# Reciprocal deviations of the norms of three output pieces: ScalarE instead of GpSimd

## The chip, the cores and the metric

The kernel runs on all 8 cores of one Trainium2 chip, the same program on each. Every core takes one row of the batch (1024 tokens of 128 channels) and all the weights; the cores exchange nothing. The time of a run is that of its slowest core, in microseconds of the device.

## The reference

One transformer layer, in fp32, for x of shape (8, 1024, 128):

```python
x = x + layernorm(attention(layernorm(x)))
x = x + layernorm(ffn(layernorm(x)))

def layernorm(x):                      # no gain, no bias
    return (x - mean(x)) / sqrt(var(x) + 1e-5)

# attention: 16 heads of 8 channels with rotary q and k, all causal; 6 plain softmax heads,
# 4 with scores 1 / (1e-6 + hyperbolic distance(q, k)), 6 on normalized q and k; then y @ proj_w.T + proj_b
# ffn: relu(x @ Wq1.T + b1) @ Wq2.T + b2, with Wq1, Wq2 rounded to -1, 0, 1
```

Each token thus passes four norms. The first one is taken ahead of attention (a0 and a1 in the kernel). The other three, after the projection, ahead of the ffn and after the ffn, are what the change is about.

## The kernel before

The text names the engines TensorE (PE in the profile), VectorE (DVE), ScalarE (ACT), GpSimd (POOL) and SyncE (SP). The work is cut into stages. A single list, ORDER, written out by hand, gives the order of all stages (lines 171 to 188); every engine walks this list from its start to its end and issues, for each stage, the instructions that are its own. So an engine's queue is in the order of the list, and an instruction that waits for a semaphore holds up everything behind it on its engine. Stages of one name are taken in rising number: the second `proj` of the list is that of piece 1.

Most of the list is attention: `fill` and `pv` are the scores and weighted sums of the plain heads, and the names with `h_` those of the hyperbolic ones, whose last step on ScalarE is `h_exp` (line 830). After that the 1024 tokens are closed in four pieces of 4, 2, 1 and 1 blocks of 128 tokens (PIECES: 0, 1, 2, 3). Piece 0 is closed while attention still runs. Pieces 1, 2 and 3 make the kernel's tail. For a piece, the stages are:

- `oev`, `ot`, `yT`: the attention sums are taken from PSUM, transposed and divided, and transposed again. The copy of `yT` out of PSUM is ScalarE's for pieces 1 to 3 (line 879), VectorE's for piece 0.
- `proj`: projection on TensorE (line 728). VectorE adds the bias (line 1163), takes the statistics of the norm (946) and the mean and variance from them, which the text calls the aggregate (950).
- `c_mid`: VectorE scales (line 955), adds to x (1176) and takes the statistics of the second norm. `c_norm`: it scales by them.
- `cT`: transpose; the copy is ScalarE's for pieces 1 to 3 (line 879).
- `f1`: first matrix of the ffn (line 741); bias and relu on ScalarE for pieces 1 to 3 (line 887). Piece 1 has two `f1` stages of two instructions, pieces 2 and 3 one each of four.
- `f2`: second matrix (line 750); VectorE adds the bias and takes the statistics of the third norm.
- `c_out`: VectorE scales and adds to x; SyncE stores the piece.

Results that TensorE leaves for these stages lie in two PSUM banks (psM), which the stages use in turn: a stage's matmuls start only when the one before the last has been copied out.

Between the aggregate and the scaling of each norm stands the reciprocal deviation, 1/sqrt(var + eps), one column for each block of a piece. GpSimd computes it by two instructions, an add (line 1227) and a power of -0.5 (line 1229), in `inverse_deviation`, which it runs at the stages `proj`, `c_mid` and `f2`. VectorE's scaling waits for the semaphore `ln_rstd`.

The end of ORDER, from the last steps of attention, is

```
h_cosh h_pv pv h_pv pv h_lnd h_inv oev_h oev fill*2 h_lnd ot ot_h yT pv*2 oev h_inv h_exp*2 proj h_pv oev_h ot ot_h yT
oev c_mid h_pv oev_h ot ot_h c_norm proj yT cT proj c_mid*2 f1 c_norm*2 f1 f2 cT*2 c_out*2 f1*2 f2*2 c_out*2
```

Here the first `yT` and `proj` are those of piece 1. On ScalarE, the only table load is the one at its start, of a set that holds Exp and Ln.

Of the kernel before, what the change touches and what calls it, by code (L numbers as in the profile page):

```python
# [10 lines left out]
ACT = mybir.ActivationFunctionType  # L11
# [53 lines left out]
def span(step):  # L65

    c, s = STEPS[step]
    t0 = max(HALF * c, P * s)
    return t0, HALF * (c + 1) - t0, P * s >= HALF * c
# [11 lines left out]
F1_UNITS = [[("f1", p, k, HALF // (P * n)) for k in range(0, FB, HALF // (P * n))] for p, (_, n) in enumerate(PIECES)]  # L81


LAST_GROUP = ROUNDS[-1][0]


def sums(g, c):
    if g not in (LAST_GROUP, HYP_GROUP):
        return [(g, HB * c, HB)]
    return [(g, first, n) for first, n in PIECES if first // HB == c]  # L90
# [92 lines left out]
h_inv h_exp max0 h_ln h_exp max0 h_root max0 h_pv max0*7 fill hs max0 ot h_ln fill hv pv*2 max0*4 fill max0*2 h_root  # L183
yT m_split0 pv fill*2 mts0 proj h_cosh pv*2 h_cosh h_pv fill*2 pv fill*2 h_lnd oev c_mid pv fill*2 hs*2 h_inv hs fill
c_norm h_lnd fill hv pv cT fill h_pv ot f1 h_inv h_ln*2 hv f1*2 h_exp f1 h_root*2 pv*2 fill*2 h_cosh f2 h_exp fill*2
h_cosh h_pv pv h_pv pv h_lnd h_inv oev_h oev fill*2 h_lnd ot ot_h yT pv*2 oev h_inv h_exp*2 proj h_pv oev_h ot ot_h yT
oev c_mid h_pv oev_h ot ot_h c_norm proj yT cT proj c_mid*2 f1 c_norm*2 f1 f2 cT*2 c_out*2 f1*2 f2*2 c_out*2
"""

# [58 lines left out]
def build(nc, x, wqkv, wproj, bproj, curv, w1, b1, w2, b2, consts, out):  # L248
    with ExitStack() as ctx:
        def sb(name, shape, dt=F32):  # L250
            return ctx.enter_context(nc.sbuf_tensor(name, shape, dt))
# [4 lines left out]
        def sem(name):  # L256
            return ctx.enter_context(nc.semaphore(name))
# [35 lines left out]
        epsln = sb("epsln", [P, HB])  # L293
# [40 lines left out]
        oev = sb("oev", [P, 2, HALF])  # L334
# [13 lines left out]
        LN_BLOCKS = dict(zip(LN, [(0, HB), (HB, HB)] + PIECES))  # L348
        st6, mv, vare, rstd = ({x: sb(f"{name}_{x}", [P, LN_BLOCKS[x][1]] + w) for x in LN}
                               for name, w in (("st6", [6]), ("mv", [2]), ("vare", []), ("rstd", [])))  # L350
# [38 lines left out]
        ln_stats, ln_aggr, ln_vare, ln_rstd, ln_out = (  # L389
            {x: sem(f"{name}_{x}") for x in LN} for name in ("ln_stats", "ln_aggr", "ln_vare", "ln_rstd", "ln_out"))  # L390
# [33 lines left out]
        h_cosh = sem("h_cosh")  # L424
        h_dist = {where: sem(f"h_dist_{where}") for where in ("pool", "vector")}
        h_lnd = sem("h_lnd")
# [55 lines left out]
        def reached(e, s, n):  # L482
            if n > 0:
                e.wait_ge(s, n)
# [9 lines left out]
        def computed(e, u):  # L494
            e.wait_ge(misc_full, UNIT_AT[u] + 1)
# [7 lines left out]
        def freed(u):  # L503
            return misc_free[UNIT_AT[u] % 2]
# [284 lines left out]
        def _(e):  # L789
# [4 lines left out]
            e.wait_ge(first_in, 3 * 16)  # L794
            nc.scalar.activation(identb, ident, ACT.Identity).then_inc(identb_set, 1)

            def ordinary(n, hr):
                w = span(POSITIONS[n][1])[1]
                i = S_AT[n, hr]
                e.wait_ge(s_full, i + 1)  # L800
                reached(e, pv_done, n - PR + 1)
                nc.scalar.activation(Pt[:, n % PR, hr[0]:hr[1], 0:w], scores_of(i, hr[1] - hr[0], w), ACT.Exp  # L802
                                     ).then_inc(s_free[i % 2], 1)
# [27 lines left out]

            def stage(u):
                what = u[0]
                if what == "xT":
                    computed(e, u)
                    nc.scalar.activation(xT[:, HALF * u[1]:HALF * u[1] + HALF], misc(u), ACT.Identity).then_inc(freed(u), 1)
# [43 lines left out]
                if what == "f1" and u[1] > 0:  # L880
# [5 lines left out]
                    for k in range(nk):  # L886
                        last = nc.scalar.activation(hT[:, k0 + k, cols(p)], misc(u)[:, w * k:w * k + w], ACT.Relu,
                                                    bias=b1_sb[:, k0 + k:k0 + k + 1])
                    last.then_inc(freed(u), 1)
                if what == "hm_root":  # L890
                    c = u[1]
# [4 lines left out]
                if what == "hm_dist":  # L896
                    c = u[1]
                    e.wait_ge(hm_w, c + 1)
                    nc.scalar.activation(hm[:, c, 3], hm[:, c, 3], ACT.Ln, bias=1.0).then_inc(hm_cosh, 1)
                if what == "hm_split":  # L900
                    c = u[1]
# [317 lines left out]
        def _(e):  # L1219
# [4 lines left out]
            def inverse_deviation(x, m):  # L1224
                nb = LN_BLOCKS[x][1]
                e.wait_ge(ln_aggr[x], nb * (m + 1))
                nc.gpsimd.tensor_tensor(vare[x][:, :], mv[x][:, :, 1], epsln[:, 0:nb], ALU.add).then_inc(ln_vare[x], 1)  # L1227
                e.wait_ge(ln_vare[x], m + 1)
                nc.gpsimd.tensor_tensor(rstd[x][:, :], vare[x][:, :], mhalf[:, 0:nb], ALU.pow).then_inc(ln_rstd[x], 1)

            def stage(u):
                what = u[0]
                if what == "a_stats":
                    inverse_deviation(f"a{u[1]}", 0)
                if what in ("proj", "c_mid", "f2"):
                    inverse_deviation(f"c{u[1]}", ("proj", "c_mid", "f2").index(what))
                if what == "fills":
                    nc.gpsimd.memset(V[:, :, :], 1.0).then_inc(v_ones, 1)
                    nc.gpsimd.memset(ones_row[:, :], 1.0).then_inc(ones_set, 1)
                    e.wait_ge(curv_inv, 1)  # L1240
                    nc.gpsimd.tensor_tensor(rcv[:, :], icv[:, :], half[:, :], ALU.pow).then_inc(curv_root, 1)
                if what == "qkv":

                    tb = u[1]
                    e.wait_ge(rot_ready, tb + 1)
                    nc.gpsimd.tensor_tensor(qk[:, tb, :], rot1[:, tb % 2, :], rot2[:, tb % 2, :], ALU.add).then_inc(rotq_ready, 1)
                if what == "n_term":

                    i = u[1]
                    done = 6 * i  # L1250
                    n4, p4 = (a[:, i].rearrange("p (n s) h -> p n s h", s=2)[:, :, :, N_NORM:] for a in (nrm, pwr))
                    t, r = term[:, i], trest[:, i]
                    rep = lambda a, s: a[:, :, s, :].unsqueeze(2).broadcast_to([P, HB, NPART, N_HYP])
                    of_q = lambda m: hn[:, i, :, 0, :, m, :]
                    of_k = lambda m: hn[:, i, :, 1, m, :, :]
                    e.wait_ge(newt_step, 3 * i + 3)
                    nc.gpsimd.tensor_tensor(t, p4, n4, ALU.mult).then_inc(term_step, 1)
                    e.wait_ge(term_step, done + 1)
                    nc.gpsimd.tensor_tensor(t, t, sgn[:, :, :].unsqueeze(1).broadcast_to([P, HB, 2, N_HYP]), ALU.mult).then_inc(term_step, 1)
                    e.wait_ge(term_step, done + 2)  # L1260
                    nc.gpsimd.tensor_copy(of_q(0), rep(t, 0))
                    nc.gpsimd.tensor_copy(of_k(0), rep(t, 1)).then_inc(term_step, 1)
                    e.wait_ge(term_step, done + 3)
                    nc.gpsimd.tensor_tensor(r, t, hn[:, i, :, :, 0, 0, :], ALU.subtract).then_inc(term_step, 1)
                    e.wait_ge(term_step, done + 4)
                    nc.gpsimd.tensor_copy(of_q(1), rep(r, 0)).then_inc(term_step, 1)
                    nc.gpsimd.tensor_copy(of_k(1), rep(r, 1)).then_inc(term_step, 1)
                    e.wait_ge(term_step, done + 6)
                    nc.gpsimd.tensor_tensor(of_q(2), rep(r, 0), of_q(1), ALU.subtract)
                    nc.gpsimd.tensor_tensor(of_k(2), rep(r, 1), of_k(1), ALU.subtract).then_inc(hn_ready, 1)  # L1270
# [72 lines left out]
```

## Time and profile before

| what | value |
|---|---|
| time, 3 runs | median 259.69 us (258.0 to 268.28) |
| time of the profiled execution | 261.63 us |
| its span, slowest core (core 6) | 259.8 us |
| spans of the cores | 250.6 to 259.8 us |
| mean granted TensorE clock of the cores | 0.836 (core 6) to 0.897 (core 1) |
| busy: PE, DVE, ACT, POOL | 69%, 74%, 70%, 59% of the span |

The profile is of one execution. Its span runs from the first to the last instruction of the slowest core; the time of the run is 1.8 us longer. The granted clock is a share of 2.4 GHz and has two levels, 0.5 and 1.0. Busy shares are averages over stages with different limits, so what follows is read from the tail alone. All rows are of core 6 where nothing else is said, in microseconds from the span's start.

### The profile page before, as it was taken

To read this page: it belongs to the slowest core of one execution; us is meant where nothing else is said; L and a number is where in the kernel's file an instruction comes from. 1 tells how busy PE (TensorE), PEld (TensorE's weight loads), DVE (VectorE), ACT (ScalarE), POOL (GpSimd) and SP (SyncE) were. 2 spreads that over 40 slices of the span, in tenths; PEclk is the share of its full clock that TensorE was granted. 3 is DMA by queue.
4 is the path that set the end of the run, shared out by engine and by line. 5 is a ranking of instruction groups with operands and counts; after the bars stand their busy time and mean duration, and the time that the engine had idled before them with its cause. 6 is when DMAs were issued, how large, how long until landed. Compare 5 with 4: busy or idle time off the path is not lost.

```text
span 259.8 us, 3519 instructions; the slowest of 8 cores (250.6 to 259.8 us)
## 1 busy us (share of the span) xinstructions
PE 180.1 (69%) x1052; PEld 78.1 (30%) x1066; DVE 191.7 (74%) x431; ACT 180.8 (70%) x190; POOL 152.8 (59%) x137
## 2 busy tenths in 40 slices
PE   0195330476695988888777685886885879984973
PEld 0141330132232343222333212321333223742662
DVE  2667763494979658999899979978996796346755
ACT  8513632082279986899799899689886699994241
POOL 9853538806406659929498571953493649876522
PEclk9998555575568589999999855899997999999599
DMA  2318557555410000000000000000000000000002
GB/s 78 112 25 85 35 158 182 175 139 144 153 45 2 3 0 1 3 0 0 3 2 3 0 0 1 0 3 1 0 4 1 1 0 3 0 3 0 1 0 81
DMA packets 6355, 9.37 MB, mean 36 GB/s; under 512 B 886, under 2 KB 5342, under 8 KB 5762
## 3 DMA queue, kind: packets, MB, share of 16 engines
q1 hardware_dynamic: 6338, 9.16, 14.5%
q8 instruction: 9, 0.15, 0.2%
q14 instruction: 8, 0.07, 0.1%
HBM read 6.82 MB, written 2.24 MB: 35 GB/s over the span
## 4 chain that ended last, share of the span: by engine, by line
PE 37%; DVE 31%; DMA 9%; ACT 8%; issue 6%; SPq 5%; POOL 2%; POOLq 0%; DVEq 0%; ACTq 0%
PE psO L647 9%; DVE mx L1051 9%; PE psS L634 6%; PE psM L694 6%; DMA KA<-k_parts 5%; PE psM L618 4%; PE psM L750 3%; DVE Rt L978 3%; ACT Pt L802 3%; PE psM L741 2%; DMA x<-x 2%; DVE Ut L971 2%; PE psM L675 2%; DVE early L971 2%; DVE mB L1091 2%
## 5 line engine op out<-in xcount | busy, mean ns | idle before, releaser
L802 ACT ACTIVATE Pt<-psS 128x1024 f32<-128x1024 f32 (+2 forms) x60 | 53.9, 938 | 27.7 <-PE psS L637 20.9
L1051 DVE TENSOR_REDUCE mx<-psM 128x1 f32<-128x512 f32 (+3 forms) x96 | 59.0, 652 | 10.5 <-PE psM L697 5.7
L471 POOL TENSOR_TENSOR Rt<-Rt,mB 128x2048 f32<-128x2048 f32 (+3 forms) x11 | 39.1, 3558 | 18.0 <-ACT Rt L823 9.4
L694 PE MATMUL psM<-KA,QA 128*128 128x512 bf16 (+3 forms) x115 | 37.1, 368 | 17.0 <-DVE mx L1051 9.1
L634 PE MATMUL psS<-QA,KA 128*128 128x512 bf16 (+3 forms) x140 | 38.3, 362 | 2.6 <-ACT Pt L802 1.7
L460 POOL TENSOR_TENSOR Rt<-Rt,early 128x2048 f32<-128x2048 f32 (+1 forms) x5 | 20.7, 4131 | 28.3 <-ACT Rt L811 28.2
L464 POOL TENSOR_SCALAR Rt<-Rt,rcv 128x512 f32<-128x512 f32 (+3 forms) x40 | 25.9, 648 | 15.0 <-ACT Rt L815 12.3
L647 PE MATMUL psO<-Pt,V 128*32 128x512 f32 (+3 forms) x288 | 32.1, 544 | 0.9 <-ACT Pt L802 0.9
L694 PEld LDWEIGHTS psM<-KA,QA 128*128 128x128 bf16 x120 | 10.7, 102 | 45.6 <-DVE mx L1051 27.5
L667 PE MATMUL psM<-QA,KA 128*128 128x512 bf16 (+3 forms) x43 | 14.2, 387 | 14.7 <-DMA KA<-terms 9.0
L807 ACT ACTIVATE Rt<-Rt 128x2048 f32<-128x2048 f32 (+3 forms) x12 | 17.7, 1489 | 5.6 <-DVE Rt L978 5.6
L815 ACT ACTIVATE Rt<-Rt 128x2048 f32<-128x2048 f32 (+3 forms) x12 | 17.6, 1483 | 4.6 <-POOL Rt L460 4.6
L634 PEld LDWEIGHTS psS<-QA,KA 128*128 128x128 bf16 x144 | 13.7, 104 | 21.0 <-issue 11.4
L830 ACT ACTIVATE Rt<-Rt 128x2048 f32<-128x2048 f32 (+3 forms) x12 | 17.7, 1491 | 3.0 <-POOL Rt L1290 1.8
L971 DVE TENSOR_SCALAR early<-psM 128x512 f32<-128x512 f32 x20 | 13.1, 684 | 8.7 <-remote 7.4
L637 PE MATMUL psS<-kb,identb 128*128 128x128 bf16 (+1 forms) x72 | 18.2, 260 | 0.1
L819 ACT ACTIVATE Rt<-Rt 128x2048 f32<-128x2048 f32 (+3 forms) x12 | 17.7, 1482 | 0.2 <-DVE Rt L464 0.2
L811 ACT ACTIVATE Rt<-Rt 128x2048 f32<-128x2048 f32 (+3 forms) x12 | 17.7, 1484 | 0.1
L823 ACT ACTIVATE Rt<-Rt 128x2048 f32<-128x2048 f32 (+3 forms) x12 | 17.7, 1486 | 0.0
L460 POOL TENSOR_TENSOR Rt<-Rt,Ut 128x512 f32<-128x512 f32 (+2 forms) x5 | 15.8, 3159 | 2.4 <-ACT Rt L811 2.2
L697 PE MATMUL psM<-kb,identb 128*128 128x128 bf16 (+2 forms) x56 | 15.9, 283 | 0.3 <-issue 0.3
L1227 POOL TENSOR_TENSOR vare_c<-mv_c,epsln 128x1 f32<-128x1 f32 (+2 forms) x12 | 2.5, 206 | 20.8 <-DVE mv_c L950 20.8
(147 smaller groups left out, 334.4 us busy)
## 6 DMA issues: line engine op xcount, KB each, us to landing
QA<-q_parts SPq DMA_DIRECT2D x12, 192.0 KB
KA<-k_parts SPq DMA_DIRECT2D x12, 192.0 KB
q_parts<-sp SPq DMA_DIRECT2D x2, 384.0 KB, 5.6
k_parts<-sp SPq DMA_DIRECT2D x2, 384.0 KB, 5.6
x<-x SPq DMA_DIRECT2D x2, 256.0 KB, 4.8
w_sb<-w SPq DMA_DIRECT2D x2, 256.0 KB, 3.1
Rt<-consts SPq DMA_DIRECT2D x1, 384.0 KB, 6.5
out<-x SPq DMA_DIRECT2D x1, 256.0 KB, 2.4
```

Of the source, the lines that this page charges most:

```text
L460: engine.tensor_tensor(tile(k), tile(k), Ut[k % 2][:, :, 0:span(k)[1]], ALU.add).then_inc(pass_done_by, 1)
L464: last = engine.tensor_scalar(tile(k)[:, h, :], tile(k)[:, h, :], rcv[:, h:h + 1], EPS_HYP, ALU.mult, ALU.add)
L471: engine.tensor_tensor(tile(k), tile(k), mB[:, :, t0 - HALF * c:t0 - HALF * c + w], ALU.subtract).then_inc(sub_done[place("shift", k)], 1)
L634: last = nc.tensor.matmul(o[:, j, :], keys(slot, s), queries(slot, t0, w), start=j == h, stop=not diag, skip_group_check=True)
L637: last = nc.tensor.matmul(o[:, h:h + per, 0:P], identb, mask_kq.unsqueeze(1).broadcast_to([P, per, P]), start=False, stop=True, skip_group ...
L647: last = nc.tensor.matmul(psO[32 * h:32 * h + 32, int(g == HYP_GROUP), o:o + w], V[:, s, VW * (G * g + h):VW * (G * g + h) + 32], tile[:, ...
L694: last = nc.tensor.matmul(o[:, s - s0, :], queries(s, P * tb, P), KA[:, kh, s, 0:kn], start=s == s0, stop=not diag, skip_group_check=True)
L802: nc.scalar.activation(Pt[:, n % PR, hr[0]:hr[1], 0:w], scores_of(i, hr[1] - hr[0], w), ACT.Exp).then_inc(s_free[i % 2], 1)
L807: nc.scalar.activation(tile(k), tile(k), ACT.Ln).then_inc(h_ln, 1)
L811: nc.scalar.activation(tile(k), tile(k), ACT.Exp, scale=0.5).then_inc(r_ready, 1)
L971: nc.vector.tensor_scalar(Ut[k % 2][:, h0:h0 + nh, 0:w], misc(u)[:, 0:nh * w].rearrange("p (h t) -> p h t", h=nh), -1.0, ARG_MIN, ALU.mult ...
L1051: nc.vector.tensor_reduce(mx[:, kh, i0:i0 + ns, tb], misc(u)[:, 0:ns * kn].rearrange("p (s k) -> p s k", s=ns), AX.X, ALU.max).then_inc(fr ...
```

## The change

For pieces 1, 2 and 3 the reciprocal deviation is computed by ScalarE: a Ln with the epsilon as a bias column, then an Exp with a scale of -0.5. ScalarE runs the pair at the stages `proj`, `c_mid` and `f2` of the list, ahead of whatever else it has in them. GpSimd keeps piece 0 and the norm ahead of attention. In ORDER the second of the two last `h_exp` moves behind `proj` of piece 1. That is a change on ScalarE alone, since `h_exp` has an instruction on no other engine.

```diff
--- before.py
+++ after.py
@@ -81,6 +81,7 @@
 F1_UNITS = [[("f1", p, k, HALF // (P * n)) for k in range(0, FB, HALF // (P * n))] for p, (_, n) in enumerate(PIECES)]
 
 
+NORMS = ("proj", "c_mid", "f2")
 LAST_GROUP = ROUNDS[-1][0]
 
 
@@ -183,7 +184,7 @@
 h_inv h_exp max0 h_ln h_exp max0 h_root max0 h_pv max0*7 fill hs max0 ot h_ln fill hv pv*2 max0*4 fill max0*2 h_root
 yT m_split0 pv fill*2 mts0 proj h_cosh pv*2 h_cosh h_pv fill*2 pv fill*2 h_lnd oev c_mid pv fill*2 hs*2 h_inv hs fill
 c_norm h_lnd fill hv pv cT fill h_pv ot f1 h_inv h_ln*2 hv f1*2 h_exp f1 h_root*2 pv*2 fill*2 h_cosh f2 h_exp fill*2
-h_cosh h_pv pv h_pv pv h_lnd h_inv oev_h oev fill*2 h_lnd ot ot_h yT pv*2 oev h_inv h_exp*2 proj h_pv oev_h ot ot_h yT
+h_cosh h_pv pv h_pv pv h_lnd h_inv oev_h oev fill*2 h_lnd ot ot_h yT pv*2 oev h_inv h_exp proj h_exp h_pv oev_h ot ot_h yT
 oev c_mid h_pv oev_h ot ot_h c_norm proj yT cT proj c_mid*2 f1 c_norm*2 f1 f2 cT*2 c_out*2 f1*2 f2*2 c_out*2
 """
 
@@ -794,6 +795,13 @@
             e.wait_ge(first_in, 3 * 16)
             nc.scalar.activation(identb, ident, ACT.Identity).then_inc(identb_set, 1)
 
+            def inverse_deviation(x, m):
+                nb = LN_BLOCKS[x][1]
+                e.wait_ge(ln_aggr[x], nb * (m + 1))
+                nc.scalar.activation(vare[x][:, :], mv[x][:, :, 1], ACT.Ln, bias=epsln[:, 0:1]).then_inc(ln_vare[x], 1)
+                e.wait_ge(ln_vare[x], m + 1)
+                nc.scalar.activation(rstd[x][:, :], vare[x][:, :], ACT.Exp, scale=-0.5).then_inc(ln_rstd[x], 1)
+
             def ordinary(n, hr):
                 w = span(POSITIONS[n][1])[1]
                 i = S_AT[n, hr]
@@ -831,6 +839,8 @@
 
             def stage(u):
                 what = u[0]
+                if what in NORMS and u[1] > 0:
+                    inverse_deviation(f"c{u[1]}", NORMS.index(what))
                 if what == "xT":
                     computed(e, u)
                     nc.scalar.activation(xT[:, HALF * u[1]:HALF * u[1] + HALF], misc(u), ACT.Identity).then_inc(freed(u), 1)
@@ -1232,8 +1242,8 @@
                 what = u[0]
                 if what == "a_stats":
                     inverse_deviation(f"a{u[1]}", 0)
-                if what in ("proj", "c_mid", "f2"):
-                    inverse_deviation(f"c{u[1]}", ("proj", "c_mid", "f2").index(what))
+                if what in NORMS and u[1] == 0:
+                    inverse_deviation("c0", NORMS.index(what))
                 if what == "fills":
                     nc.gpsimd.memset(V[:, :, :], 1.0).then_inc(v_ones, 1)
                     nc.gpsimd.memset(ones_row[:, :], 1.0).then_inc(ones_set, 1)
```

## Rows read from the trace of the kernel before

**Rows 1.** Chain of waits from 242 us: start, duration, engine, tile, line.
```profile
243.05 0.39 ACT xT L879
...
243.49 3.50 PE psM L741 x8
...
247.07 0.85 ACT qk L887 x2
...
248.06 2.04 PE psM L750 x16
...
250.93 0.91 PE psM L741 x8
...
253.12 2.21 PE psM L750 x16
...
256.07 0.19 DVE mv_c L950
...
256.33 0.20 POOL vare_c L1227
...
257.26 0.36 DVE xn L955
```

**Rows 2.** VectorE's waits, 230 to 262 us: total, times, longest.
```profile
DVE xn L955 <- POOL rstd_c L1229: 1.1, 2, 0.7
```

**Rows 3.** Instructions of ScalarE around 149 us: start, duration, shapes.
```profile
148.53 0.29 ACT L903 ACTIVATE hm<-hm,epsb 128x16 f32<-128x16 f32 x1
148.86 0.22 ACT L905 ACTIVATE hm<-hm 128x16 f32<-128x16 f32 x1
148.98 1.89 ACT L811 ACTIVATE Rt<-Rt 128x2048 f32<-128x2048 f32 x1
```

**Rows 4.** Instructions in order of time, first norm of piece 1.
```profile
236.06 0.25 DVE L950 BATCH_NORM_AGGREGATE mv_c<-st_c 128x2 f32<-128x6 f32 x2
...
237.26 0.63 ACT L830 ACTIVATE Rt<-Rt 128x512 f32<-128x512 f32 x1 [0.95 <-POOL Rt L1290]
```

**Rows 5.** The same view, pieces 2 and 3 and second norms.
```profile
242.13 0.28 ACT L879 ACTIVATE xT<-psM 128x128 f32<-128x128 f32 x1 [3.06 <-PE psM L618]
...
242.64 0.18 DVE L950 BATCH_NORM_AGGREGATE mv_c<-st_c 128x2 f32<-128x6 f32 x1
242.75 0.64 PE L728 MATMUL psM<-wp_sb,xT 128*128 128x128 f32 x2
...
243.42 0.29 DVE L1163 TENSOR_TENSOR xn<-psM,bp_sb 128x128 f32<-128x128 f32 x1 [0.60 <-PE psM L728]
...
246.49 0.18 DVE L950 BATCH_NORM_AGGREGATE mv_c<-st_c 128x2 f32<-128x6 f32 x1
...
250.28 0.28 ACT L879 ACTIVATE xT<-psM 128x128 f32<-128x128 f32 x1 [2.37 <-PE psM L618]
...
251.16 0.25 DVE L950 BATCH_NORM_AGGREGATE mv_c<-st_c 128x2 f32<-128x6 f32 x2
```

**Rows 6.** The same view on core 1, relus of piece 1.
```profile
236.90 1.74 ACT L887 ACTIVATE qk<-psM,b_sb 128x256 f32<-128x256 f32 x4 [2.22 <-PE psM L741]
```

**Rows 7.** Windows of core 0: length, busy (count) by engine, clock, DMA, GB/s.
```profile
140.25:142.25 2.00, 0.00 (x0) 0.00 (x0) 2.00 (x4) 1.17 (x3) 1.42 (x2) 1.00 0.00 0
142.25:144.25 2.00, 1.79 (x12) 0.45 (x12) 1.80 (x5) 1.97 (x4) 1.85 (x3) 0.57 0.00 0
```

**Rows 8.** The same view on core 7.
```profile
186.25:189.00 2.75, 0.00 (x0) 0.00 (x0) 2.61 (x5) 2.75 (x4) 1.77 (x1) 1.00 0.00 0
190.50:194.25 3.75, 3.75 (x26) 1.05 (x24) 3.24 (x13) 0.00 (x0) 1.34 (x2) 0.54 0.01 3
194.25:195.25 1.00, 1.00 (x12) 0.53 (x8) 0.00 (x0) 0.27 (x1) 0.83 (x3) 1.00 0.00 0
```

**Rows 9.** The same view on core 6, f1 and f2 of piece 1.
```profile
243.49:245.66 2.17, 2.17 (x5) 1.81 (x6) 1.86 (x8) 0.00 (x0) 1.13 (x4) 0.50 0.00 0
248.06:250.08 2.02, 2.02 (x17) 1.89 (x17) 0.00 (x0) 0.00 (x0) 0.00 (x0) 1.00 0.00 0
```

## The prediction

> **What bounds the kernel now.** I read the chain of waits of the slowest core first, from 235 us on, because nothing the change touches runs earlier for pieces 1 to 3. It shows [rows 1] that the tail is one string of TensorE stages joined by copies and norms: f1 of piece 1 (3.50 us), its relus on ScalarE, f2 of piece 1 (2.04), then f1 of pieces 2 and 3 (the chain follows the first 0.91), relus, f2 of both (2.21), and a last norm. GpSimd stands in it once, in that last norm: from the end of the aggregate, 256.07 + 0.19 = 256.26, to the scaling at 257.26, 1.00 us. The view of VectorE's waits agrees [rows 2]: of nine small pairs on GpSimd only two made VectorE wait, 1.1 us in all. So there is little to win. The question is what the same pairs do in ScalarE's queue, which carries every copy and relu of that string.
>
> **The pair itself.** Removed: nine pairs on GpSimd (three norms of three pieces). Added: nine Ln and Exp pairs on ScalarE. The nearest rows are the Ln with a bias column and the Exp behind it on 16 columns [rows 3]: Exp starts 0.33 us after Ln and takes 0.22, so the result is there 0.55 after Ln starts; the next instruction starts 0.12 after Exp, so the pair holds the engine 0.45 us. With 0.04 and 0.03 for the two semaphores (steps of that size stand between engines in the chain) a norm waits 0.62 us in place of 1.00. One or two columns in place of 16 might save some hundredths; I keep 0.55, bounds 0.45 to 0.60. Gain where it lies on the path: 0.38 us.
>
> **Piece 1, first norm.** This is why one h_exp moved behind proj. The aggregate ends at 236.06 + 0.25 = 236.31; the second h_exp on ScalarE waits for GpSimd until 237.26, with 0.95 us of idle ahead of it [rows 4]. The pair fits in: 236.35 to 236.80. Cost nothing, gain nothing (VectorE has other work queued before it scales). If that idle were gone, h_exp would come 0.45 late. The pair of c_mid of piece 1 lies in idle time too.
>
> **First block: pieces 2 and 3 ahead of f1 of piece 1.** In the written order proj of piece 2 stands ahead of yT of piece 3 and cT of piece 1, whose copies are ScalarE's, and proj 3 and both c_mid stand ahead of the first f1. GpSimd had nothing else left to do there; ScalarE has the path.
> - Proj 2: the aggregate ends at 242.64 + 0.18 = 242.82 [rows 5]. Ln at 242.86, engine free at 243.31. The yT copy of piece 3, which ran at 242.13, now starts there and ends at 243.59. The cT copy of piece 1, which ended at 243.44 [rows 1], ends near 243.93.
> - TensorE's proj 3 needs the yT copy. It started at 242.75 and its result reached VectorE at 243.42 [rows 5]. Now it starts at 243.64, takes 0.64 and reaches VectorE at 244.28: +0.86. It also stands ahead of f1 on TensorE, so f1 starts at 244.3, +0.8.
> - VectorE runs proj 3, c_mid 2, c_mid 3, c_norm 2 and 3 in this order without gaps, so all shift by 0.86. The last aggregate of c_mid 3 ended at 246.49 + 0.18 = 246.67 [rows 5]; now at 247.53.
> - ScalarE reaches the relus only after the pair of c_mid 3: 247.57 + 0.45 = 248.02. Before, only the last two relus, at 247.07, came after TensorE's f1 [rows 1]. Now f1 is done (between 247.4 and 248.6, by the clock), and all four relus come in a row: 1.74 us on the core where they did that already [rows 6]. End 249.76, f2 of piece 1 at 249.9 where it was 248.06 [rows 1]: **+1.8 us**.
>
> **Second block: f2 of piece 1 ahead of cT 2 and cT 3.** Before, ScalarE copied cT of piece 2 at 250.28, while the aggregate of f2 ended only at 251.16 + 0.25 = 251.41 [rows 5]. Now the pair stands ahead of that copy. Shifted by 1.8, the aggregate ends at 253.2; the pair leaves the engine at 253.7, the copy takes 0.28, and f1 of piece 2 starts at about 254.05 in place of 250.93: 3.1 late, so this block adds **+1.3 us**. C_out of piece 1, which frees nothing on the path, moves with it.
>
> **Last norms.** F2 of pieces 2 and 3 stand behind all relus, nothing is queued behind them, and VectorE waits directly: **-0.4 us**. Sum without a change of clock: 1.8 + 1.3 - 0.4 = +2.7 us. Bounds: +2.0 (the pair at 0.45, and proj 3 hidden by its own pipeline, about 0.35 each) to +3.2.
>
> **TensorE's clock.** The two blocks tear holes into TensorE's work: some 0.7 us ahead of proj 3, 1.3 to 2.5 us between f1 and f2 of piece 1 (1.07 before, from 246.99 to 248.06), and 0.7 and 1.3 us around cT 3. In this trace such holes have a price. I went through quarter-microsecond windows of all cores. In all 16 stretches in which TensorE, at full clock, had no matmul for 2.00 or 2.75 us (two on each core; the first and the last are [rows 7] and [rows 8]) the granted clock fell to its lower level, 1.2 GHz, 2.3 to 4.8 us after the stretch began, and came back only after steady work; in the last it was low for 3.75 us. The 1.07 us hole of the kernel before was not followed by a fall: f2 behind it ran at full clock [rows 9].
>
> The price of the lower level: in f1 of piece 1 the granted clock was 0.50 and four matmuls of 256 columns took 2.17 us, 0.27 us for each 128 columns; in f2 it was 1.00 and some 17 instructions of 128 columns took 2.02 [rows 9]. So 16 matmuls of 128 columns that take 2.0 us at full clock are worth, as an estimate, 4.3 at the lower: +2.3 for each of f2 of piece 1, f1 of pieces 2 and 3, and f2 of pieces 2 and 3. Put the fall 3 us after f1 ends near 247.4: it comes in the middle of f2 of piece 1 (+1.1). Work then is thin (two holes), so f1 of pieces 2 and 3 is low as well; there the path went by 2.19 us to f2 and would go by 4.3 (+2.1). I take f2 of the two as full again, since under steady work the clock of [rows 8] was back after 3.75 us, with 0.3 off because TensorE then no longer waits for relus. Sum 1.1 + 2.1 - 0.3 = +2.9; bounds 0 (no fall) to 6.5 (all three low). Should f1 of piece 1 stay low throughout, because of the hole ahead of it, its own length still hides behind the pair of c_mid 3, the hole behind it shrinks to 1.3 us, and f2 of piece 1 starts low; I get +2 to +4 for the rest, no other sum.
>
> The Trainium skill (TensorE: Matmul & The Clock Gate, HAM oscillation — how this bites in real kernels) describes bursts of about 2 us of matmuls that each start at the low clock because the waits between them are long. Its advice on gaps would let holes as short as these pass without a fall, which is the first rival below; the rows of 2.00 us show a fall.
>
> **Total.** 2.7 + 2.9 = +5.6 us. The profiled execution took 261.63 (span 259.8, 1.8 around it), 1.94 above the median. Its slowest core was late before the tail began; the tail's rows repeat on the other cores within a few tenths, except for f1 at changing clock, so I add to the median: 259.69 + 5.6 = **265.3 us**.
>
> **The rivals.**
> - *The queue costs its 2.7 us and the clock holds* (or is low only for a fraction of one stage): 261.7 to 263.9. For it: TensorE's work in the tail is dense between the holes, and one hole of 1.07 us passed. Against it: sixteen of sixteen longer ones.
> - *All of the tail after f1 runs low*: 2.7 + 6.5 = +9.2, with one stage spared +7: 266.9 to 268.9. Against it: under steady work the clock came back [rows 8].
> - *Faster: the pair is reached with its statistics already there.* Then ScalarE blocks nobody and VectorE gains 0.38 in each of its two waits [rows 2]: -0.8, 258.9. It decides at one place: whether ScalarE comes to proj 2 after 242.8. Against it: ScalarE had been idle 3.06 us ahead of the yT copy at 242.13 [rows 5], so it comes early.
> - *The change does not do what it says* because each Ln and Exp brings a table load: 18 more loads would give well over +10. Against it: the Ln and Exp behind one another in [rows 3] have none between them.
>
> **How the numbers follow.** Forecast (queue and a partly low clock, 263.9 to 267) 0.58; clock holds 0.29; all low 0.08; faster 0.03; table loads 0.02. A measurement here can tell about 2%, 5.2 us, from no change; the bound is 264.9. Of the forecast about 0.18 falls below it, so slower is 0.40 + 0.08 + 0.02 = 0.50. The faster rival's 258.9 lies within the bound; with 0.02 for scatter beyond it, faster is 0.02 and within 0.48. Range: to leave out no more than 2 in 10, from 261.8, near the bottom of the first rival, to 267.8, the middle of the low-clock case.
>
> **What would show it.** Right: in the profile after, ScalarE idles ahead of Ln in proj 2, c_mid 2 and 3 and f2 of piece 1, released by VectorE's aggregate; the yT copy of piece 3 comes behind Exp; the four relus of piece 1 run in a row after the pair of c_mid 3; cT 2 follows the pair of f2. TensorE's granted clock is 0.5 in part of f2 of piece 1 and of f1 of pieces 2 and 3. Wrong: relus of piece 1 inside f1, a clock at 1.0 after f1, a pair much longer than 0.55, or any table load.

## The result

The changed kernel takes 263.85 us (median of 5 runs, 263.54 to 269.35) where the kernel before takes 259.34 (median of 5): ratio 1.0184, 95% interval 1.0149 to 1.0219. It is slower, by 4.5 us between the medians and 4.8 by the ratio; whether by more than 2% the interval leaves open. The forecast was 265.3. The profiled execution took 263.97 us, its slowest core is core 7 (span 262.0), and the eight spans are 255.5 to 262.0. Ratios here and below leave out runs in which one die ran disturbed or which lasted over 1.5% longer than the fastest of their kernel; the profiled executions of e2_fill, e5_hole2 and e8_reorder_busy are such runs, but their tails show the same on both dies.

**The profile after, beside the rows of before.** These are instructions in order of time on core 7 (start and duration in us, engine, line, tiles, and in brackets the idle time ahead and what ended it). They answer to [rows 5] and [rows 6]. Line 960 is the aggregate, 801 and 803 the pair on ScalarE, 889 the copy of yT or cT, 897 the relus, 742 f1 and 751 f2.

```profile
239.30 0.18 DVE L960 BATCH_NORM_AGGREGATE mv_c<-st_c 128x2 f32<-128x6 f32 x1
239.52 0.30 ACT L801 ACTIVATE vare_c<-mv_c,epsln 128x1 f32<-128x1 f32 x1 [2.00 <-DVE mv_c L960]
239.85 0.20 ACT L803 ACTIVATE rstd_c<-vare_c 128x1 f32<-128x1 f32 x1
239.96 0.54 ACT L889 ACTIVATE xT<-psM 128x128 f32<-128x128 f32 x2
...
240.27 0.80 PE L729 MATMUL psM<-wp_sb,xT 128*128 128x128 f32 x2 [0.66 <-ACT xT L889]
...
241.11 0.29 DVE L1173 TENSOR_TENSOR xn<-psM,bp_sb 128x128 f32<-128x128 f32 x1 [1.62 <-PE psM L729]
...
244.18 0.18 DVE L960 BATCH_NORM_AGGREGATE mv_c<-st_c 128x2 f32<-128x6 f32 x1
...
244.40 0.30 ACT L801 ACTIVATE vare_c<-mv_c,epsln 128x1 f32<-128x1 f32 x1 [0.64 <-DVE mv_c L960]
244.73 0.20 ACT L803 ACTIVATE rstd_c<-vare_c 128x1 f32<-128x1 f32 x1
244.84 1.55 ACT L897 ACTIVATE qk<-psM,b_sb 128x256 f32<-128x256 f32 x4
...
246.54 3.65 PE L751 MATMUL psM<-w_sb,qk 128*128 128x128 f32 x16 [2.62 <-ACT qk L897]
...
251.27 0.25 DVE L960 BATCH_NORM_AGGREGATE mv_c<-st_c 128x2 f32<-128x6 f32 x2
...
251.56 0.30 ACT L801 ACTIVATE vare_c<-mv_c,epsln 128x2 f32<-128x2 f32 x1 [5.17 <-DVE mv_c L960]
251.89 0.20 ACT L803 ACTIVATE rstd_c<-vare_c 128x2 f32<-128x2 f32 x1
252.00 0.43 ACT L889 ACTIVATE xT<-psM 128x128 f32<-128x128 f32 x2
...
252.31 2.78 PE L742 MATMUL psM<-xT,w_sb 128*128 128x128 f32 x16 [1.28 <-ACT xT L889]
...
254.88 2.92 PE L751 MATMUL psM<-w_sb,qk 128*128 128x128 f32 x16
```

First group: the aggregate of proj 2 ends at 239.48, the pair follows after 2.00 us in which ScalarE had only waited for it, and the copies of yT (piece 3) and cT (piece 1) run in one stretch right behind, at 239.96. Proj 3 on TensorE is released by that copy. Second group: the last c_mid norm; its pair ends, and all four relus run without a break, 1.55 us, though f1 had been done at 243.9. TensorE had no matmul for 2.62 us ahead of f2. Such a stretch between two stages is called a hole here. Third group: ScalarE waits 5.17 us for the aggregate of f2 and copies the two cT of pieces 2 and 3 only then; in [rows 5] the first of them was copied while f2's statistics were still being taken.

The end of the chain of waits (start, duration, engine, tile, line) answers to the last lines of [rows 1]:

```profile
258.56 0.19 DVE mv_c L960
...
258.78 0.31 ACT vare_c L801
...
259.11 0.21 ACT rstd_c L803
...
259.35 0.36 DVE xn L965
```

From the aggregate's end, 258.75, to the scaling, 259.35, pass 0.60 us, where it was 1.00. VectorE's waits for the reciprocal deviation are down from 1.1 us in [rows 2] to 0.4.

Windows of core 7 answer to [rows 9]: hole, f2 of piece 1, hole, f1 of pieces 2 and 3, f2 of both. Each line gives the length, the busy time and count of PE, PEld (its weight loads), DVE, ACT and POOL, the granted clock, and the share and rate of DMA. In the second hole TensorE has only the two cT transposes (0.44 us).

```profile
243.90:246.54 2.64, 0.02 (x2) 0.04 (x1) 0.94 (x4) 1.96 (x6) 0.00 (x0) 1.00 0.00 0
246.54:250.19 3.65, 3.65 (x17) 3.49 (x17) 0.00 (x0) 0.00 (x0) 0.00 (x0) 0.53 0.00 0
250.19:252.31 2.12, 0.44 (x2) 0.14 (x1) 1.95 (x9) 0.72 (x4) 0.00 (x0) 1.00 0.00 0
252.31:254.90 2.59, 2.59 (x17) 2.59 (x17) 1.85 (x5) 1.27 (x5) 0.00 (x0) 0.72 0.24 72
254.90:257.80 2.90, 2.90 (x17) 2.71 (x16) 0.77 (x3) 1.15 (x4) 0.00 (x0) 0.66 0.25 72
```

The clock is full through the first hole (1.00) and 0.53 in f2, which takes 3.65 us instead of 2.02; full again in the second hole, and down once more in the two last stages (0.72 and 0.66). Core 2 shares the first fall and not the second (f2 of piece 1, f1 of pieces 2 and 3, f2 of both):

```profile
245.94:249.08 3.14, 3.13 (x17) 2.96 (x17) 0.00 (x0) 0.00 (x0) 0.00 (x0) 0.61 0.00 0
251.21:253.26 2.05, 2.05 (x16) 1.86 (x16) 1.85 (x5) 0.91 (x5) 0.00 (x0) 1.00 0.04 11
253.66:255.85 2.19, 2.19 (x16) 1.93 (x16) 0.77 (x3) 1.04 (x5) 0.00 (x0) 1.00 0.41 115
```

**The tail of all cores.** The slowest core of a run is often one that was late long before the tail, so the kernels are compared by the tail itself. The table gives medians of the eight cores, read from the instructions of TensorE and VectorE on each, in us from the start of the second last weighted sum of the hyperbolic heads (128x256, line 647 before) to each of five events: the start of f1 of piece 1, of f2 of piece 1, of f1 of pieces 2 and 3, the end of f2 of both, and the end of the last addition on VectorE.

| kernel | f1, piece 1 | f2, piece 1 | f1, 2 and 3 | f2 ends | end | ratio to before, interval |
|---|---|---|---|---|---|---|
| before | 7.13 | 11.74 | 14.45 | 18.99 | 21.61 | 1 |
| after | 7.84 | 13.50 | 19.09 | 24.18 | 26.39 | 1.0184, 1.0149 to 1.0219 |
| e1_reorder | 7.13 | 11.98 | 14.69 | 19.23 | 21.45 | 0.9955, 0.9893 to 1.0016 |
| e2_fill | 7.83 | 13.50 | 17.64 | 22.28 | 24.50 | 1.0121, 0.9982 to 1.0259 |
| e4_f2_1_back | 7.84 | 13.50 | 17.80 | 22.34 | 24.55 | 1.0128, 0.9976 to 1.0281 |
| e5_hole2 | 7.13 | 13.33 | 17.36 | 21.96 | 24.58 | 1.0099, 1.0058 to 1.0140 |
| e6_second_only | 7.13 | 11.99 | 16.13 | 20.77 | 22.98 | 1.0085, 1.0046 to 1.0124 |
| e7_c_mid_only | 7.13 | 12.48 | 15.19 | 19.74 | 22.35 | 1.0038, 1.0003 to 1.0073 |
| e8_reorder_busy | 7.02 | 10.10 | 12.80 | 17.35 | 19.56 | 0.9911, 0.9876 to 0.9947 |
| e9_before_busy | 7.08 | 10.15 | 12.86 | 17.40 | 20.01 | 0.9875, 0.9821 to 0.9929 |
| e10_h_exp_back | 7.84 | 13.50 | 19.02 | 23.66 | 25.88 | one run |
| e11_proj_only | 7.84 | 12.03 | 14.74 | 19.28 | 21.89 | one run |

The mean end is 21.61 before and 26.41 after: 4.80 us, all of the loss. By its parts, as means: f2 of piece 1 starts 1.76 late; it takes 3.44 instead of 2.02, +1.42; the hole behind it is 2.12 instead of 0.69, +1.43; from the start of the next f1 to the end of the last f2 it is 5.14 instead of 4.55, +0.59; from there to the end 2.21 instead of 2.62, -0.41.

### The profile page after: what moved, and what is told of

The parts are those of the page before. It is cut to its first block, busy times and chain, and to the rows that moved or that the text cites. A ratio compares the mean times of both kernels' runs of the same rounds, so it can differ in the third digit from the quotient of the medians.

```text
span 262.0 us, 3533 instructions; the slowest of 8 cores (255.5 to 262.0 us)
## 1 busy us (share of the span) xinstructions
PE 183.5 (70%) x1066; PEld 80.5 (31%) x1066; DVE 192.0 (73%) x431; ACT 185.0 (71%) x208; POOL 148.5 (57%) x119
## 4 chain that ended last, share of the span: by engine, by line
PE 40%; DVE 36%; issue 10%; ACT 9%; POOL 2%; DMA 2%; SPq 1%; DVEq 0%; ACTq 0%; POOLq 0%
DVE mx L1061 11%; PE psO L648 9%; PE psS L635 7%; PE psM L695 5%; PE psM L619 4%; PE psM L751 4%; ACT Pt L810 3%; DVE Rt L988 3%; DVE Ut L981 2%; DVE early L981 2%; PE psM L668 2%; PE psM L676 2%; DMA x<-x 2%; PE psM L742 2%; DVE mB L1101 2%
## 5 line engine op out<-in xcount | busy, mean ns | idle before, releaser
L635 PE MATMUL psS<-QA,KA 128*128 128x512 bf16 (+3 forms) x144 | 39.1, 362 | 1.7 <-ACT Pt L810 1.5
L465 POOL TENSOR_SCALAR Rt<-Rt,rcv 128x512 f32<-128x512 f32 (+3 forms) x40 | 28.9, 723 | 15.1 <-ACT Rt L823 12.5
L668 PE MATMUL psM<-QA,KA 128*128 128x512 bf16 (+3 forms) x48 | 16.0, 387 | 16.0 <-issue 9.4
L698 PE MATMUL psM<-kb,identb 128*128 128x128 bf16 (+2 forms) x56 | 14.7, 262 | 0.0
L988 DVE SCALAR_TENSOR_TENSOR Rt<-early 128x2048 f32<-128x2048 f32 (+1 forms) x6 | 12.2, 2026 | 0.9 <-PE psO L648 0.9
```

Of the source, the lines that this page charges most:

```text
L465: last = engine.tensor_scalar(tile(k)[:, h, :], tile(k)[:, h, :], rcv[:, h:h + 1], EPS_HYP, ALU.mult, ALU.add)
L635: last = nc.tensor.matmul(o[:, j, :], keys(slot, s), queries(slot, t0, w), start=j == h, stop=not diag, skip_group_check=True)
L668: last = nc.tensor.matmul(misc(u)[:, w * h:w * h + w], keys(slot, STEPS[k][1]), queries(slot, t0, w), start=True, stop=True, skip_group_ch ...
L988: nc.vector.scalar_tensor_tensor(Rt[:, k % RR, :, 0:w], u_t, 2.0, u_t, ALU.add, ALU.mult).then_inc(v2_ready, 1)
```

## The experiments

**Theory:** the pairs cost by where they stand in ScalarE's queue (2.8 us in two blocks), and the holes that this leaves in TensorE's work bring the lower clock (the rest). **Rivals:** the pairs load ScalarE wherever they stand; the clock falls for reasons of its own; one of the blocks makes all of it.

**Same pairs, other places.** In the changed kernel, ScalarE's loop runs a pair behind a given stage:

```diff
+PAIRS_AFTER = {("proj", 1): [("c1", 0)], ("c_mid", 1): [("c1", 1)], ("cT", 1): [("c2", 0)], ("proj", 3): [("c3", 0)],
+               ("f1", 1, 2, 2): [("c2", 1), ("c3", 1)], ("cT", 3): [("c1", 2)], ("f2", 2): [("c2", 2)],
+               ("f2", 3): [("c3", 2)]}
...
-                if what in NORMS and u[1] > 0:
-                    inverse_deviation(f"c{u[1]}", NORMS.index(what))
...
+                    for x, m in PAIRS_AFTER.get(u, ()):
+                        inverse_deviation(x, m)
```

> All nine pairs stay on ScalarE, but stand in its queue behind the copies and relus that the path needs (proj 2 behind the cT copy of piece 1, both c_mid of pieces 2 and 3 behind the last relus of piece 1, f2 of piece 1 behind the cT copy of piece 3). Theory (the loss comes from where the pairs stand in the queue, and the holes that they tear): the yT copy of piece 3, f1 and f2 are back at their old places, the hole ahead of f2 of piece 1 is 1.1 us again, and the last norm is 0.4 us shorter: 0.4 us faster than the kernel before, ratio 0.997 to 1.000. Rival (the pairs as such load ScalarE too much, wherever they stand): a third or more of the loss stays, ratio 1.006 or more.

Measured: ratio 0.9955 (0.9893 to 1.0016); the interval holds no difference from before and excludes the rival's 1.006. The tail gives the size: f2 of piece 1 took 2.02 us behind a hole of 1.07 to 1.08 on all eight cores, and the end came 0.41 us sooner after the last f2. About half of that was lost again, as f1 of piece 1, which starts at its old place, ran a little longer at the low clock here (3.71 us on average, 3.53 before); the mean end is 21.39 against 21.61. Instructions in order of time, core 0 of this kernel (804 and 806 are the pair, 890 the copy, 898 the relus, 754 f2):

```profile
238.25 0.38 ACT L890 ACTIVATE xT<-psM 128x256 f32<-128x256 f32 x1 [0.64 <-PE psM L622]
238.53 0.28 ACT L804 ACTIVATE vare_c<-mv_c,epsln 128x1 f32<-128x1 f32 x1
...
242.33 0.84 ACT L898 ACTIVATE qk<-psM,b_sb 128x256 f32<-128x256 f32 x2 [0.64 <-PE psM L745]
243.06 0.29 ACT L804 ACTIVATE vare_c<-mv_c,epsln 128x1 f32<-128x1 f32 x1
...
243.31 2.02 PE L754 MATMUL psM<-w_sb,qk 128*128 128x128 f32 x16 [1.08 <-ACT qk L898]
```

The cT copy comes first and the pair of proj 2 behind it; the last relus end at 243.17, and the pairs of c_mid run beside f2. Nine pairs on ScalarE cost nothing when nothing that the path needs is queued behind their waits.

**Matmuls into the holes.** Into the changed kernel:

```diff
+BUSY = {("proj", 3): 1, ("f2", 1): 7, ("cT", 3): 1, ("f1", 2, 0, 4): 4}
...
+            def keep_busy(n):
+                for _ in range(n):
+                    nc.tensor.matmul(psS[:, 0, 0:HALF], identb, kb[:, 0:HALF], start=True, stop=True, skip_group_check=True)
...
             def unit(u):
                 what = u[0]
+                keep_busy(BUSY.get(u, 0))
```

> The changed kernel with 13 more matmuls of 512 columns, whose results nobody reads, put into TensorE's three holes (1 ahead of proj 3, 7 ahead of f2 of piece 1, 1 ahead of cT 3 and 4 behind it). Theory (the low clock comes from the holes): the granted clock stays up after f1, f2 of piece 1 takes 2.0 us in place of 3.1 to 3.75, the two last f1 2.0 and the last f2 2.2; only the queue's 2.8 us are left, ratio to the kernel before 1.008 to 1.012. Rival (the clock falls at its own times, or f2 is slow for a reason other than the clock): f2 of piece 1 stays above 3 us and the ratio at 1.018 or more.

Measured: ratio 1.0121, with an interval too wide to decide (0.9982 to 1.0259). The trace decides. Every core started f2 13.49 to 13.51 us into the tail, as in the changed kernel, and ended at 24.48 to 24.50: the queue's loss to 0.1 us, and nothing else. Windows of its core 2 (hole ahead of f2 of piece 1, f2, f1 of pieces 2 and 3):

```profile
243.20:245.80 2.60, 1.82 (x10) 0.77 (x9) 0.76 (x3) 1.96 (x6) 0.00 (x0) 1.00 0.00 0
245.57:247.59 2.02, 2.01 (x18) 1.97 (x18) 0.00 (x0) 0.00 (x0) 0.00 (x0) 1.00 0.00 0
...
249.70:251.80 2.10, 2.05 (x16) 1.86 (x16) 1.87 (x5) 0.96 (x5) 0.00 (x0) 1.00 0.07 21
```

Clock 1.00 in all three, f2 in 2.02 us. With the holes filled the clock did not fall on any of eight cores.

**A hole of the same length in the kernel before,** with the pairs on GpSimd. The lines stand in ScalarE's second `f1` stage of piece 1, ahead of its wait for TensorE:

```diff
+                    if u == ("f1", 1, 2, 2):
+                        e.wait_ge(pv_done, NPOS)
+                        for i, n in enumerate((2, 3)):
+                            idle = Pt[:, i, 0:n, :]
+                            nc.scalar.activation(idle, idle, ACT.Identity)
                     computed(e, u)
```

> The kernel before, with all pairs on GpSimd, and two copies of buffers that nobody reads any more (1024 and 1536 columns, some 2.4 us) on ScalarE ahead of the last two relus of piece 1, so that f2 of piece 1 starts about 1.8 us late. Theory (a hole of this length between f1 and f2 brings the low clock, whoever tears it): hole of 2.6 to 3 us in place of 1.08, f2 of piece 1 3.1 to 3.75 us on most cores, together 2.9 to 3.5 us slower, ratio 1.011 to 1.014. Rival (the low clock belongs to the pairs or to chance): f2 stays at 2.02 us and the whole costs 1.8 us, ratio 1.007.

Measured: ratio 1.0099 (1.0058 to 1.0140), f2 of piece 1 starts 1.59 us late, holes of 2.42 to 2.72 us on the eight cores. Two lines of TensorE on its core 2:

```profile
249.63 3.42 PE L750 MATMUL psM<-w_sb,qk 128*128 128x128 f32 x16 [2.66 <-ACT qk L892]
...
253.74 2.00 PE L741 MATMUL psM<-xT,w_sb 128*128 128x128 f32 x16
```

F2 took 2.79 to 3.52 us, on all eight cores more than 2.02, and the clock was full at the end of the hole on each: the fall needs no pair on ScalarE. F2 was a little shorter than expected on three cores (2.79 to 2.95, where 3.1 to 3.75 was put for most). The mean end came 3.0 us later, as expected; the ratio's interval alone would also admit the rival's 1.007.

**The blocks one by one.** Here and in the next two, a function says which pairs ScalarE runs; GpSimd runs the others.

```diff
+def on_scalar(what, p):
+    return p > 0 and (what, p) != ("f2", 1)
...
-                if what in NORMS and u[1] > 0:
+                if what in NORMS and on_scalar(what, u[1]):
...
-                if what in NORMS and u[1] == 0:
-                    inverse_deviation("c0", NORMS.index(what))
+                if what in NORMS and not on_scalar(what, u[1]):
+                    inverse_deviation(f"c{u[1]}", NORMS.index(what))
```

> The changed kernel with one pair, that of f2 of piece 1, back on GpSimd. Theory (two separate blocks): the second hole, between f2 of piece 1 and f1 of pieces 2 and 3, goes back from 2.12 to 0.69 us, the first block keeps its 1.8 us and its low clock in f2 of piece 1 (1.1 to 1.7 us), and the last norm keeps its gain of 0.4: 2.5 to 3.3 us slower than before, ratio 1.010 to 1.013. Rival (the pair of f2 of piece 1 alone makes most of the loss): ratio 1.006 or less.

Measured: ratio 1.0128, interval wide (0.9976 to 1.0281). In the trace the first block is whole (f2 at 13.50, 3.15 to 3.65 us long), the second hole is back to 0.68 to 0.79, and the last f2 takes 2.19, as before, on all cores; mean end 24.48, 2.9 us after that of before.

```diff
-    return p > 0 and (what, p) != ("f2", 1)
+    return p > 0 and (what, p) not in (("proj", 2), ("proj", 3), ("c_mid", 2), ("c_mid", 3))
```

> The changed kernel with the four pairs of the first block (proj and c_mid of pieces 2 and 3) back on GpSimd; what is left on ScalarE is all of piece 1 and the last norms. Theory (the second block costs its own 1.3 to 1.45 us): f1 and f2 of piece 1 at their old places, f2 2.02 us, hole between f2 of piece 1 and f1 of pieces 2 and 3 2.1 in place of 0.69, the last norm 0.4 shorter: 1.0 us slower if the clock holds, up to 2 where it falls in the last stages, ratio 1.003 to 1.008. Rival (the second block costs only as a consequence of the first): ratio 0.999, hole 0.69.

Measured: ratio 1.0085 (1.0046 to 1.0124), just above the 1.003 to 1.008 that was expected, which the interval overlaps. The second block stands alone. ScalarE on its core 4 (807 and 809 are the pair, 895 the copies):

```profile
247.54 0.30 ACT L807 ACTIVATE vare_c<-mv_c,epsln 128x2 f32<-128x2 f32 x1 [3.53 <-DVE mv_c L966]
247.86 0.20 ACT L809 ACTIVATE rstd_c<-vare_c 128x2 f32<-128x2 f32 x1
247.97 0.43 ACT L895 ACTIVATE xT<-psM 128x128 f32<-128x128 f32 x2
```

ScalarE waits 3.53 us for the aggregate of f2 and the copies come behind. The hole is 2.11 to 2.13 on all cores, +1.43; the last norm gives 0.41 back. On two cores the clock fell behind it (last f2 3.10 and 3.14 us). On core 3 f2 of piece 1 took 3.75 us, behind a hole of only 1.08; there the granted clock was 0.50 in f1 and in that hole already, so it had not come back yet.

**The first block in halves.** In both of these kernels the end of ORDER, too, is that of the kernel before (`h_exp*2 proj`).

```diff
-    return p > 0 and (what, p) != ("f2", 1)
+    return what == "c_mid" and p > 1
```

> The kernel before with only the c_mid pairs of pieces 2 and 3 on ScalarE. It splits the first block. Theory (both parts make it: proj 2 ahead of the yT copy shifts VectorE's norms by 0.86, and the pair of c_mid 3 ahead of the relus adds the rest): f1 of piece 1 starts where it did, the relus start some 0.45 us after the last aggregate, f2 starts 0.8 to 1.0 us late instead of 1.8; hole 1.9 to 2.1; 0.8 to 1.0 us slower, up to 2.5 with a fall of the clock, ratio 1.003 to 1.010. Rival (the c_mid pairs alone make the whole block): f2 1.8 us late. Rival (proj 2 alone makes it): f2 at its old place.

```diff
-    return what == "c_mid" and p > 1
+    return what == "proj" and p > 1
```

> The kernel before with only the proj pairs of pieces 2 and 3 on ScalarE, the other half of the first block. Theory (proj 2 ahead of the yT copy delays proj 3 and f1 by 0.7, but the relus then follow f1 directly): f1 of piece 1 starts 0.7 us late, f2 0 to 0.9 us late, depending on when the clock comes back in f1, hole 1.1. Rival (this half makes the block by itself): f2 1.8 us late.

Measured: f2 of piece 1 starts 0.74 us late with the c_mid pairs alone (ratio 1.0038, 1.0003 to 1.0073) and 0.29 late with the proj pairs alone; both together, as in the changed kernel, 1.76. ScalarE with the c_mid pairs (core 1; 903 are the relus), then with the proj pairs (core 1; 895 the copies):

```profile
244.08 0.29 ACT L807 ACTIVATE vare_c<-mv_c,epsln 128x1 f32<-128x1 f32 x1 [0.65 <-DVE mv_c L966]
244.41 0.20 ACT L809 ACTIVATE rstd_c<-vare_c 128x1 f32<-128x1 f32 x1
244.51 1.55 ACT L903 ACTIVATE qk<-psM,b_sb 128x256 f32<-128x256 f32 x4
```

```profile
238.87 0.29 ACT L807 ACTIVATE vare_c<-mv_c,epsln 128x1 f32<-128x1 f32 x1 [3.79 <-DVE mv_c L966]
239.19 0.20 ACT L809 ACTIVATE rstd_c<-vare_c 128x1 f32<-128x1 f32 x1
239.30 0.53 ACT L895 ACTIVATE xT<-psM 128x128 f32<-128x128 f32 x2
...
242.21 0.84 ACT L903 ACTIVATE qk<-psM,b_sb 128x256 f32<-128x256 f32 x2 [0.30 <-PE psM L748]
243.41 0.84 ACT L903 ACTIVATE qk<-psM,b_sb 128x256 f32<-128x256 f32 x2 [0.36 <-PE psM L748]
```

In the first the relus stand behind the last c_mid pair; in the second the copies stand behind the pair of proj 2 (3.79 us of wait), f1 starts 0.71 late, and then half of the relus run inside f1 again. Part of that delay is made up because f1 then runs less of its time at the low clock (its median is 3.12 us there, 3.53 before). The halves do not add up: the proj pairs make VectorE's norms 1.02 us late, which costs little by itself, but counts in full when the relus wait for the last of those norms (0.74 + 1.02 = 1.76). With the c_mid pairs alone the hole was 1.58 to 1.91 us, and the clock fell on three of eight cores in f2.

**The moved h_exp.** The changed kernel with the old end of ORDER:

```diff
-... oev h_inv h_exp proj h_exp h_pv oev_h ...
+... oev h_inv h_exp*2 proj h_pv oev_h ...
```

> The changed kernel with both h_exp ahead of proj of piece 1, as in the kernel before. Theory (the first pair of piece 1 lies in cover either way): the pair starts only after the second h_exp, about 0.9 us later than in the changed kernel, VectorE's scaling in c_mid of piece 1 comes 0 to 0.1 us later, and the tail is the changed kernel's, its queue part 24.5 us plus the clock's share. Rival (without the move the pair delays c_mid of piece 1 and with it all that follows): f1 of piece 1 starts 0.3 us or more later.

Measured, in one run: f1 of piece 1 starts at 7.84 and f2 at 13.50, as in the changed kernel; the ends differ by the clock of the last stages alone. ScalarE on its core 3:

```profile
236.56 0.63 ACT L838 ACTIVATE Rt<-Rt 128x512 f32<-128x512 f32 x1 [0.95 <-POOL Rt L1300]
237.10 0.28 ACT L801 ACTIVATE vare_c<-mv_c,epsln 128x2 f32<-128x2 f32 x1
237.41 0.20 ACT L803 ACTIVATE rstd_c<-vare_c 128x2 f32<-128x2 f32 x1
```

The pair starts behind the second h_exp and still ends 0.06 us ahead of VectorE's scaling, which on both kernels comes 2.00 us after the second last weighted sum. The move did not matter. The run's 266.61 us belongs to a core whose tail began at 235.67 us; that of the slowest core of the changed kernel's profile began at 233.02.

**A version that is faster than both.** The kernel of the first experiment with matmuls as above in the holes from attention's last steps on, now at any stage of TensorE's loop:

```diff
+BUSY = {("h_pv", 10): 4, ("yT", 2): 2, ("ot_h", 3, 7, 1): 4, ("yT", 3): 1, ("cT", 1): 1, ("f2", 1): 4, ("cT", 3): 1,
+        ("f2", 2): 1}
...
             for u in STAGES:
+                keep_busy(BUSY.get(u, 0))
                 if u[0] in IN_BANKS:
```

> The first experiment's kernel (pairs behind the copies and relus) with 18 more matmuls of 512 columns, whose results nobody reads, in TensorE's holes from the last steps of attention on. Theory (the tail's clock follows the holes, those of attention's end too): the clock no longer falls ahead of f1 of piece 1, which then takes about 1.9 us in place of 3.5 to 3.8; the path gains some 1.5 us there and 0.4 at the end, ratio to the kernel before 0.991 to 0.995. Rival (the added matmuls stand in the way, or f1's place on the path is taken by VectorE's norms): f1 is shorter but f2 starts less than 0.5 us earlier, ratio 0.997 or more.

Measured: ratio 0.9911 (0.9876 to 0.9947). Windows of f1 of piece 1, of the hole and of f2 on its core 4, to be laid beside [rows 9]:

```profile
246.94:248.99 2.05, 2.05 (x9) 1.69 (x10) 1.74 (x8) 1.48 (x6) 0.00 (x0) 0.96 0.00 0
248.99:250.07 1.08, 0.86 (x5) 0.22 (x3) 0.91 (x4) 1.06 (x4) 0.00 (x0) 1.00 0.00 0
250.07:252.09 2.02, 2.02 (x18) 1.96 (x18) 0.75 (x3) 0.63 (x4) 0.00 (x0) 1.00 0.00 0
```

F1 ran at 0.96 where [rows 9] has 0.50 for its first 2.17 us, and took 1.99 to 2.10 us on the eight cores in place of 2.97 to 3.78; f2 starts 1.64 us sooner than before. The same lines (this BUSY, `keep_busy` and its call in the loop) in the kernel before, with all pairs on GpSimd:

> The kernel before (all pairs on GpSimd) with the same 18 added matmuls as the kernel of the last experiment. Theory (holes set the clock, and a pair well placed on ScalarE is worth 0.4 us in the last norm and nothing elsewhere): f1 of piece 1 about 2.0 us, f2 of piece 1 some 1.6 us earlier, the end 0.4 us later than with the reordered pairs; tail from the second last attention sum to the end 19.9 to 20.1 us against 19.6 there and 21.6 before, ratio 0.992 to 0.996. Rival (the gain needs the reordered pairs, since GpSimd's norms then set the path): tail above 20.5.

Measured: ratio 0.9875 (0.9821 to 0.9929), tail 20.01, f1 of piece 1 1.99 to 2.05 us. The tail is as expected, 1.6 us shorter than before; the ratio is below the 0.992 to 0.996 expected, at least 1.8 us, and what makes it larger than the tail is not shown. So 1.6 of the 2.05 us by which the tail shrank in e8_reorder_busy are the clock's. The reordered pairs shorten the tail by another 0.45 us, which the times of the two kernels, taken in different series, do not show; which of the two is faster as a whole stays open.

## Why the prediction came out as it did

- **The pair.** Put at 0.55 us and 0.62 with its semaphores; measured 0.60 from aggregate to scaling, and 0.44 of ScalarE's time (244.40 to 244.84). The last norm gained 0.41 where 0.38 was put. No table was loaded between them.
- **Piece 1, first norm.** Right that it lies in cover; the cover is wider than said, since even behind the second h_exp the pair is in time.
- **First block, +1.8.** Measured +1.76, by the steps given: proj 3 behind the copy, relus behind the pair of c_mid 3. That the size fits is in part luck, since two terms were off and cancel: proj 3 took 0.80 us, not 0.64, so that VectorE's norms came 1.02 late and not 0.86, and the relus took 1.55 us in a row, not 1.74. Left out was that the two steps need each other: alone they cost 0.29 and 0.74.
- **Second block, +1.3.** Measured +1.43. I took the old start of f1 from the chain of waits, 250.93, where its eight matmuls follow the cT transpose; the first of them had started 0.17 us earlier, at 250.76, while that transpose was still counted as running.
- **The clock, +2.9.** The step that missed in size. The direction and the place were right: f2 of piece 1 ran low on all eight cores, on seven because the clock fell behind holes of 2.29 to 2.63 us, on core 3 because it had not come back in f1 (0.50 in f1, hole and f2; the case the prediction named at the end of its step).
  - F2 of piece 1 cost +1.42 where +1.1 was put, and two errors partly cancel in that 1.1. A fall 3 us after 247.4, in an f2 that starts at 249.9, comes a quarter into its 2.0 us and not in its middle; measured were 2.70 to 3.02 us after the end of f1, 0.1 to 0.7 us into f2. And the price was too high: the window of [rows 9] that gave 0.27 us for each 128 columns holds five matmuls (x5), not four. Sixteen, put at 4.3 us at the low clock, took 3.75 on core 3, where it was 0.50 throughout.
  - F1 and f2 of pieces 2 and 3 were put at +1.8 for every core, and cost +0.59 on average: +0.9 to +1.4 on cores 0, 3, 5 and 7, and 0.1 on the others. This is the term that failed. "Work then is thin (two holes), so f1 of pieces 2 and 3 is low as well" does not hold: f2 at the low clock is itself 3 to 3.7 us of unbroken matmuls, and on seven cores the clock was full again before the second hole ended (1.00 in all of it on core 7). It had to fall anew, and did so on three, those with 1.00 in all of the second hole; on the other four it came back only within that hole (0.75 to 0.87 there) and stayed. What makes this difference is not shown.
- **The time.** 1.76 + 1.43 - 0.41 = 2.8 for the queue, where 2.7 was put, and 2.0 for the clock, where 2.9 was put. The 263.85 lies just below the 263.9 at which the forecast's own case begins, and within the 261.7 to 263.9 of the rival with a steady clock; the time alone could not have told the two apart. The granted clock does: that rival is what the matmuls in the holes showed, and not the changed kernel's case. The loss came to 1.8%, with an interval on both sides of the 2% that the text gave an even chance. (For the rival with one stage spared, the text's own +7 gives 266.7 and not 266.9.)

The Trainium skill (TensorE: Matmul & The Clock Gate, HAM oscillation — how this bites in real kernels) describes short bursts of matmuls that each start low because of the waits between them, and its advice would let gaps as short as these pass. The trace agrees in part: f2 of piece 1 paid for the hole ahead of it, with 3.09 to 3.65 us on seven cores where 2.02 is its full-clock time, but it started at full clock and the fall came 0.1 to 0.7 us later. On the gaps the two differ, and the measurement decides: seven cores of the changed kernel show a fall behind holes of 2.29 to 2.63 us, and so do all cores of e4_f2_1_back, e5_hole2 and e10_h_exp_back behind 2.31 to 2.72.

## What to carry to other kernels

An instruction that moves to another engine brings its wait along: ask what stands behind it in that queue, and put it behind everything the path needs sooner; the shorter instruction (0.60 in place of 1.00 us) is worth only what its own wait was worth, 0.4 us here. A delay in a tail of short matmul bursts can be paid twice, once as time and once as clock (here 2.8 and 2.0 us), so count the holes it makes in TensorE's work. Where the holes could not be closed, matmuls into an unused bank, whose results nobody reads, kept the clock up; in the tail of the kernel before they were worth 1.6 us, and the change, with its pairs placed well, 0.4.

## What the runs showed of the hardware

- The granted clock, full at the end of f1 or in the hole, was down in f2 of piece 1 on 31 of 31 cores behind holes of 2.29 to 2.72 us, on 3 of 8 behind 1.58 to 1.91 (e7_c_mid_only), and on none of 30 behind 1.07 to 1.09 (kernel before, e1_reorder, e6_second_only, e11_proj_only). On one core each of the changed kernel, e6_second_only and e11_proj_only it had not come back in f1 at all, and f2 ran low without a fall.
- Behind the second hole (2.11 to 2.13 us, with the two transposes in it) the clock, full again by its end, fell on 7 of 23 cores (changed kernel 3 of 7, e6_second_only 2 of 8, e10_h_exp_back 2 of 8).
- The length of one hole does not decide alone. In the kernel before, the clock fell ahead of f1 of piece 1 as well, on core 6 at 239.71 us (1.00 in 236.36 to 239.70, 0.50 in 239.72 to 243.49). The longest hole in the ten us before that was 1.38 us, from 234.98 to 236.36, with matmuls in bursts of 0.3 to 0.9 us around it.
- Sixteen fp32 matmuls of 128 columns took 2.02 us at full clock and 3.75 at 0.50 throughout, a factor of 1.86.
- A fall can follow closely on a return: on core 7 the clock was back at 1.00 by the second hole and down to 0.72 in the stage after it.
